# Extra turns of the unit matrix in five pauses of TensorE, in a transformer block with quantised feed-forward layers

**Trace summary.** The page is one execution under the profiler, slowest core; times in us unless marked ns, Lnnn a source line. Parts: engine busy times, 40 slices in busy tenths (PEclk is TensorE's granted clock), DMA queues, the critical chain, the costliest instruction groups (busy, mean ns, idle before and its releaser), DMA issues.

```text
span 254.7 us, 3653 instructions; the slowest of 8 cores (252.7 to 254.8 us)
## 1 busy us (share of the span) xinstructions
PE 210.2 (83%) x1186; PEld 166.9 (66%) x1186; DVE 194.0 (76%) x419; ACT 145.0 (57%) x312; POOL 143.0 (56%) x205
## 2 busy tenths in 40 slices
PE   0045857869999899699697999999998997989984
PEld 0024645658878798677475635766698996877873
DVE  3899899987988879875978726666866377699851
ACT  2155454727877777759858674231473567544651
POOL 3376767746577886963777556844513222536640
PEclk9999997979999999799999999999999998999999
DMA  6998200000000000000000000000000000000011
GB/s 164 290 338 285 53 0 0 3 3 0 0 3 0 1 3 0 0 0 4 0 0 0 21 3 0 1 4 0 0 3 0 1 3 0 0 1 3 0 41 41
DMA packets 8050, 8.07 MB, mean 32 GB/s; under 512 B 2592, under 2 KB 7200, under 8 KB 8032
## 3 DMA queue, kind: packets, MB, share of 16 engines
q1 hardware_dynamic: 7216, 7.06, 9.3%
q10 hardware_dynamic: 816, 0.79, 1.0%
HBM read 7.19 MB, written 0.52 MB: 30 GB/s over the span
## 4 chain that ended last, share of the span: by engine, by line
PE 44%; DVE 24%; POOL 12%; ACT 11%; issue 4%; DMA 2%; ACTq 1%; SPq 0%; DVEq 0%; POOLq 0%
PE gu L300 6%; PE gu L301 5%; PE gu L302 5%; POOL hq L545 4%; POOL hq L548 3%; PE hT_ps L307 3%; PE hT_ps L1477 3%; DMA w<-in_L_ffn_w_gate 2%; DVE h_room L643 2%; DVE h_room L577 2%; PE gu L1391 2%; PE gu L1467 2%; DVE w L403 2%; PE xd L300 1%; PE xd L1391 1%
## 5 line engine op out<-in xcount | busy, mean ns | idle before, releaser
L300 PE MATMUL gu<-gu_hi,f_xT_hi 128*128 128x512 f32 (+1 forms) x72 | 30.1, 419 | 1.8 <-DVE w L403 0.7
L301 PE MATMUL gu<-gu_lo,f_xT_hi 128*128 128x512 f32 (+1 forms) x72 | 28.6, 398 | 0.0
L302 PE MATMUL gu<-gu_hi,f_xT_lo 128*128 128x512 f32 (+1 forms) x72 | 28.5, 396 | 0.0
L545 POOL TENSOR_TENSOR hq<-h_magic,h_room 128x704 f32<-128x704 bf16 (+1 forms) x12 | 18.5, 1544 | 12.5 <-DVE h_room L643 12.5
L531 POOL TENSOR_TENSOR xq<-x_magic,f_xn 128x256 f32<-128x256 bf16 x12 | 8.3, 690 | 22.3 <-DVE f_xn L633 22.3
L300 PE MATMUL xd<-dn_hi,hT_hi 128*128 128x256 f32 x60 | 19.1, 318 | 1.4 <-ACT hT_lo L718 0.7
L307 PE MATMUL gu<-ident,wq 128*128 128x128 f32 x24 | 5.3, 367 | 17.1 <-POOL wq L418 14.5
L301 PE MATMUL xd<-dn_lo,hT_hi 128*128 128x256 f32 x60 | 17.5, 292 | 0.0
L302 PE MATMUL xd<-dn_hi,hT_lo 128*128 128x256 f32 x60 | 17.5, 292 | 0.0
L300 PEld LDWEIGHTS gu<-gu_hi,f_xT_hi 128*128 128x128 f32 x72 | 14.5, 201 | 4.3 <-issue 1.0
L548 POOL TENSOR_TENSOR hq<-hq,scale 128x704 f32<-128x704 f32 (+1 forms) x12 | 16.2, 1348 | 0.9
(11 more groups left out here) (338 smaller groups left out, 765.1 us busy)
## 6 DMA issues: line engine op xcount, KB each, us to landing
in_raw<-in_L_attn_in_proj_w SPq DMA_DIRECT2D x1, 1160.0 KB, 11.4
fc_raw<-in_L_attn_fc_w SPq DMA_DIRECT2D x1, 1024.0 KB, 17.9
pj_raw<-in_L_attn_proj_w SPq DMA_DIRECT2D x1, 1024.0 KB, 19.7
X<-in_L_attn_x ACTq DMA_DIRECT2D x3, 256.0 KB, 11.9
w<-in_L_ffn_w_down SPq DMA_DIRECT2D x2, 352.0 KB, 7.9
out_raw<-in_L_attn_out_proj_w SPq DMA_DIRECT2D x1, 512.0 KB, 15.4
out_x<-X SPq DMA_DIRECT2D x4, 128.0 KB, 1.9
w<-in_L_ffn_w_gate SPq DMA_DIRECT2D x1, 384.0 KB, 4.0
```

Source lines behind the costliest of these rows:

```text
L300: pe.matmul(out, w_hi, m_hi, start=start, stop=False, skip_group_check=shared)
L301: pe.matmul(out, w_hi, m_lo, start=False, stop=False, skip_group_check=shared)
L302: return pe.matmul(out, w_lo, m_hi, start=False, stop=stop, skip_group_check=shared)
L545: pool.tensor_tensor(hq[:, odd, cols], h_magic[:, odd, cols], h[:, odd, cols], ALU.subtract)\
```

**Starting point.**

- time, median of 3 (lowest to highest): 258.27 us (258.15 to 260.44)
- the profiled execution: time, span of the slowest core (3): 256.5 us, 254.8 us
- spans of the eight cores: 252.7 to 254.8 us
- mean granted clock of the cores 0 to 7: 0.966, 0.986, 0.980, 0.973, 0.973, 0.980, 0.966, 0.973
- busy on core 3: PE, DVE, ACT, POOL: 210.2, 194.0, 145.0, 143.0 us
- chain that ended last, by engine: PE 44%, DVE 24%, POOL 12%, ACT 11%

**Computes.**

```python
def fp4_quant_dequant(x):
    xb = x.reshape(shape[:-1] + (shape[-1] // BLOCK, BLOCK))
    scale = jnp.maximum(jnp.max(jnp.abs(xb), -1, keepdims=True) / 6.0, 1e-12)
    idx = jnp.searchsorted(_MID, jnp.abs(xb / scale))
    return (_GRID[idx] * jnp.sign(xb / scale) * scale).reshape(shape)

def _L0_ffn_ref(x, w_gate, w_up, w_down):          # H = 256, I = 704
    gate, y = fp4_linear(x, w_gate), fp4_linear(x, w_up)
    return fp4_linear(_silu(gate) * y, w_down)      # fp4_linear: both operands quantised, then x @ w.T

x = x + 0.5 * _L0_ffn_ref(_layernorm(x), ...)
x = x + _mamba2(_layernorm(x), ...)                 # 512 inner channels, 8 heads, state 64, 4 taps
x = x + _mlp(_layernorm(x), ...)                    # 256 -> 1024, gelu, -> 256
x = x + 0.5 * _L0_ffn_ref(_layernorm(x), ...)
```

**Modification.** A helper turns the unit matrix n times into a PSUM bank whose content nobody reads. It is called 14 times ahead of the turn of the down weights, 5 times ahead of the turn of x of tile 8, 16 and 8 times ahead of the first turn of h of tiles 0 and 7, and 6 times ahead of the last piece of the MLP. In turn_x and turn_h the waits change places, so that the bank is free before the helper runs and the wait for the quantised rows comes behind it.

```diff
@@ -308,6 +308,11 @@
                               stop=False, skip_group_check=True)
             return m
 
+        def keep_going(pe, bank, n):
+
+            for _ in range(n):
+                pe.matmul(bank[:, 0:P], ident[:, :], ident[:, :], is_transpose=True, start=True, stop=True)
+
         def subtract(pe, bank, hi):
             return pe.matmul(bank, minus_ident[:, :], hi, start=False, stop=True, skip_group_check=True)
 
@@ -419,6 +424,9 @@
                                spread(w_scale[j % 3][:, :], FP4_BLOCK), ALU.mult).then_inc(w_row_ready, 1)
 
         def turn_weights_pe(pe, j):
+            if 2 * j == EARLY:
+                pe.wait_ge(w_lo_ready, EARLY - 1)
+                keep_going(pe, bank_of(EARLY + 1), 14)
             pe.wait_ge(w_row_ready, j + 1)
             for u in (2 * j, 2 * j + 1):
                 if u == EARLY + 2:
@@ -908,9 +916,11 @@
             def turn_x():
                 if is_n:
 
-                    pe.wait_ge(xq_ready, n + 1)
                     if given[0] > 0:
                         pe.wait_ge(res_ready, given[0])
+                    if n == TILES:
+                        keep_going(pe, hT_ps, 5)
+                    pe.wait_ge(xq_ready, n + 1)
                     turn(pe, xT_ps, [xq[:, odd, tile(t)] for t in range(KD)]).then_inc(xT_ready, 1)
                     turned_x[0] = n + 1
 
@@ -922,12 +932,15 @@
             def turn_h():
                 if is_i:
 
-                    pe.wait_ge(hq_ready, i + 1)
                     if before(k - 3):
                         pe.wait_ge(hlo_ready, 2 * (k - 2))
                     elif i == 0:
 
                         pe.wait_ge(w_lo_ready, 2 * J)
+                        keep_going(pe, hT_ps, 16)
+                    if i == TILES - 1:
+                        keep_going(pe, hT_ps, 8)
+                    pe.wait_ge(hq_ready, i + 1)
                     turn(pe, hT_ps, [hq[:, par, tile(t)] for t in range(HA)]).then_inc(hT_ready, 1)
 
             def rest_h():
@@ -1625,6 +1638,8 @@
                 m.then_inc(fc_ready, 1)
             if n >= LAG:
                 ft, ring = n - LAG, (q - LAG) % RING
+                if q == PAIRS * KFF + LAG - 1:
+                    keep_going(pe, hT_ps, 6)
                 pe.wait_ge(d_hlo_ready, q - LAG + 1)
                 for t in range(PAIR):
                     m = matmul3(pe, d_pj[h][:, t * D:(t + 1) * D], d_h_hi[:, ring, tile(t)], d_h_lo[:, ring, tile(t)],
```

**Predicted.** Bound: a chain from TensorE to the other engines and back, slowed by clock falls. 1.1 + 1.1 + 0.8 - 0.3 - 0.4 = 2.3 us less: 256.0 us, 8 chances in 10 between 253.7 and 258.5.

**After the run.** The edit hardly moved the run time (-0.36%).

| | before | after |
|---|---|---|
| time, median (lowest to highest) | 258.76 us (257.08 to 260.44, 20 runs) | 257.61 us (256.91 to 258.37, 20 runs) |
| ratio, 95% interval | | 0.9964 (0.995 to 0.9979) |
| profiled execution: time; span of the slowest core | 256.5; 254.8 us | 257.11; 255.4 us |
| granted clock of the cores, mean | 0.966 to 0.986 | 0.993, core 5 0.987 |

The kernel is 0.36% faster by the ratio, 0.9 us (the medians differ by 1.15 us); 2.3 us were forecast. The profiled execution of before is one of its shortest, so the two profiles are compared stretch by stretch and not by their spans.

The account below looks back on a forecast made before the run.

Parts of the forecast that it names:

- the eight turns at 110 us: Turns ahead of tile 7's h: up to 0.9 us on cores whose clock fell before, nothing on others; apparently the 0.4 subtracted.
- That the clock falls behind pauses and that turns in them prevent it: TensorE's granted clock drops to 1.2 GHz for about 3.4 us behind some pauses; added turns fill these pauses.
- the one at 105 us: Clock fall behind a pause that no group of turns fills; forecast to stay.
- the fall at 54 us: Clock fall behind the 2.51 us pause before h of tile 0; removing it was to give about 1.1 us.
- twelve other products: Products at 214.73 to 217.29 us: 2.56 us at the lower clock, 1.43 at full; their ratio priced 54 us.
- The fall at 214 us: Clock fall at the last MLP pieces, on the chain; removing it was to give 1.1 us of PE time.
- the fall near 40 us: Clock fall at 40.3 us, beside a chain of VectorE; its removal was said to be worth nothing.
- other cores' further falls: A gain of 0.8 us in the sum, for further clock falls on other cores.
- the last groups: Turns near 214 us: the six between products that waited for nothing, 0.65 us, partly hidden; apparently the 0.3 subtracted.
- The way to the other side: Falls move to other pauses or stay; turns on the chain cost 0.65 + 0.9 + 0.2 us: 260.0 us.

**Why the prediction was partly right, and where it failed.**

**The main cause of the small gain.** Times of one core below are distances from one VectorE instruction at 26 us, ahead of all turns, to the residual sum of a tile ("tile 0" is the first, "the end" the last). The added turns do keep TensorE's clock up: three of four falls are gone. Only one of the three was worth much on nearly every core, the one at 54 us, 1.55 us at tile 0, of which 1.34 is left at tile 5; and 1.5 us of every core's time were added for it: 0.7 by the eight turns at 110 us, 0.5 by the eleven at 213 to 216 us, 0.3 by the changed order of the waits. On the core that was the slowest of the profile before and had all four falls, the sum is -1.34 (54 us) - 1.16 (214 us) + 1.5 = -1.0 us, and its end came 1.04 us earlier (226.14 to 225.10). On a core that had neither of the two falls the change cost 1.46 us.

**The slowest core.** The time is that of the slowest of eight cores, and there the change brought a new fall: in 19 of the 20 runs of the changed kernel the slowest core had the granted clock 0.987, one fall more than the 0.993 that 102 of the 160 spans show. In the profile that further fall came at 51.5 us, 0.1 us after the 16 turns had begun, and that core stood 1.2 us behind core 3 at tile 0 and at the end (226.29 us). That is no earlier than the slowest core of the profile before (226.14), yet the program gained 0.9 us (0.36%). The usual slowest core of the kernel before is worse than any of the profiled ones: in the 36 runs of it whose cores are on record it spans 255.1 to 257.4 us, median 256.4, against 254.8 in the profile. Ahead of the first mark and behind the last the 64 profiled cores spend 28.2 to 30.0 us, so a core with the four falls of the profile would span at most 256.1 us, and 22 of the 36 are longer. A fall of the missing size is on record: with only the order of the waits changed, two cores fell at 53 us for 6.8 us in place of 3.4 and ended at 227.64 us, 1.2 us behind their like, with the spans 257.1 and 257.3 us. That the slowest core of before mostly had such a fall is likely by these spans, and not shown, as no profile of before caught one.

Point by point:

- **That the clock falls behind pauses and that turns in them prevent it**: right. Over all eight cores the falls near 40, 54 and 214 us went away, and the one at 105 us, ahead of which no turns stand, stayed. It is not certain for every core: near 42 us two of 24 cores fell in the three profiles with the 14 turns. The Trainium skill says the same of the mechanism (TensorE: Matmul & The Clock Gate, section "Part 1: The HAM clock gate"): a gate with two states, 1.2 and 2.4 GHz, set by how busy TensorE has been. The trace agrees: every granted clock is 0.50 or 1.00, or a mean of the two in a window at an edge.
- **That the fall at 54 us is worth 1.1 us**: too small. It was priced by the ratio of twelve other products; measured it is 1.55 us at tile 0 and 1.34 at tile 5, and 2.7 at tile 0 where it lasted 6.8 us. The fall at 214 us (priced at 1.1 us) costs 0.9 to 1.2, the fall near 40 us (priced at nothing) 0 to 0.14 us at tile 0 when the 14 turns were taken out, though 0.4 us at tile 5 on one core. The Trainium skill (same page, section "Terms") puts the penalty of throttled time at about that time x (1 - K/N), where the clock passes K of N pulses; an estimate from it is 1.7 us for 3.4 us at half clock, and 3.4 us for 6.8. Every cost measured here lies below these estimates: 1.55 us where PE carries the chain, about 1 where it carries it in part, next to nothing beside a chain of VectorE.
- **The 0.8 us for "other cores' further falls"**: with the next step this is what failed in the sum. It was the largest part of the miss, and no row stood behind it. It took for granted that the slowest core gets rid of its further falls. By the spans above it most likely does lose one (6.8 us at 53 us, 1.2 us worse than a fall of 3.4), but the slowest core of the changed kernel has the new fall at 51.5 us, which costs 1.2 us, and nothing of the 0.8 us is left. The further falls near 40 us were nearly free.
- **That the eight turns at 110 us cost up to 0.9 us only on cores whose clock fell before and nothing on the others, 0.4 in the sum**: this mechanism failed outright. They cost 0.7 us on every core, fallen or not. On cores with the fall at 105 us the stretch from tile 6 to tile 7 took 8.42 us without the eight and 9.11 with them; on cores that had no fall there 8.7 and 9.4. Without the eight the end came 0.8 us earlier by the means, and no fall appeared behind them. They stand in no pause and protect nothing.
- **That the last groups cost 0.3 us (a price for the 6, none for the 5)**: 0.5 measured for both, on every core, against 0.9 to 1.2 saved on those that would fall. With the 16 turns as the only others, adding the 11 took the kernel from 256.77 to 255.76 us, 0.6 us by the ratios, whose intervals overlap: worth it for the slowest core.
- **Not in the sum at all: the order of the waits.** The wait for GpSimd's result was put behind the wait for a free bank in every tile, though turns stand in three places. With the order changed and no turns tile 5 came 0.27 us later; with all turns and the order of before elsewhere the kernel took 256.43 us (0.994), 0.6 us less than as changed, of which the order accounts for 0.3.
- **The way to the other side, that falls move to other pauses**: it happened to some cores. The 14 turns keep the clock up near 42 us, PE is then early and waits 1.21 us at 50 us, and some cores fall at 51.5 us. Without the 14 the kernel took 256.65 us (0.9935), and no core of its profile fell there.

The direction came out as forecast, by the mechanism that was named. That the time lies within the wide range says little for the prices: several were off, and the gains put too low at 54 us hid a part of the costs that were left out.

What stays open: how many cores fall at 51.5 us in an average run, and how many fall for 6.8 us at 53 us in the kernel before (only the mean clock of each core is recorded for the runs that are not profiled, and a harmless fall at 32 us, seen in three of the kernels, reads like any other); and what turns in the pause ahead of 105 us would give. That fall costs 0.6 us (with the 16 turns alone) to 1.3 us (with all turns and the order of before) by the cores that had none; it was not tried.

**What to carry to other kernels.**

Idle work that holds TensorE's clock up pays only where the fall would slow a chain that TensorE carries, and a group cut to the pause runs over it when a fall catches it (3.63 us in a pause of 2.5); price each fall by the distance between two marks on another engine, core against core, before filling the pause ahead of it. Put such work only where the engine truly waits on every core, and change the order of waits only there: eight turns behind a product that waited for nothing took 0.87 us and cost 0.7. With several cores the number to watch is the worst core's falls and not the mean clock, which rose from 0.975 to 0.992 for a gain of 0.36%.

**What the runs showed of the hardware.**

- A group of turns that is caught by a fall takes almost twice as long: 3.63 us for 16 instead of 1.97, and so runs over the pause that it was to fill.
- Keeping the clock up in one place can lower it in the next: with the fall near 40 us gone, PE paused 1.21 or 1.22 us at 50 us on each of 22 cores and two of them fell at 51.5 us; with the fall there the pause was 0 to 0.74 us, and none of 24 cores did.
- The same kernel falls at different places on different cores of one execution. In the changed kernel core 4 was busy for the same 1.94 us between 48.1 and 51.5 us as core 5, and kept its clock. A kernel without any turns had a core at 252.0 us and one at 257.3 us in the same execution.
- Which of two waits comes last in the program matters on TensorE: with the late one last, the turn of h started 0.15 us after the end of GpSimd's result in place of 0.06, 0.3 us over the first feed-forward layer.
